# Interaction network on 8 cores: products read the second list from PSUM, squares are made in PSUM, and the fourth list is selected earlier

**Profile.** How to read it: one execution, slowest core, us unless ns; L and a number is a source line. 1 busy time by engine, 2 the same in 40 slices (tenths; PEclk the granted TensorE clock), 3 DMA queues, 4 the chain that set the end, 5 groups by cost and what they waited for, 6 DMA issues and landing times.

```text
span 88.2 us, 1653 instructions; the slowest of 8 cores (87.9 to 88.2 us)
## 1 busy us (share of the span) xinstructions
PE 83.5 (95%) x493; PEld 62.8 (71%) x493; DVE 70.3 (80%) x219; ACT 53.7 (61%) x167; POOL 68.4 (78%) x77
## 2 busy tenths in 40 slices
PE   5999997998999999999999999999999999999980
PEld 5974452343886886887888888788788788878660
DVE  5176979998588998897898698699599868899521
ACT  3556179296787597378288559737828847921310
POOL 1189969999999899898798968877985896897000
PEclk9999999999999999999999999999999999999999
DMA  1988999999996000000000000000000000000010
GB/s 23 194 209 222 296 288 313 349 326 344 347 316 252 17 0 0 0 0 15 0 4 0 7 0 0 0 0 4 0 0 0 0 0 0 4 0 7 0 29 8
DMA packets 3809, 7.89 MB, mean 89 GB/s; under 512 B 714, under 2 KB 1674, under 8 KB 3672
## 3 DMA queue, kind: packets, MB, share of 16 engines
q1 hardware_dynamic: 3748, 7.69, 29.1%
q10 hardware_dynamic: 52, 0.09, 0.3%
HBM read 7.68 MB, written 0.10 MB: 88 GB/s over the span
## 4 chain that ended last, share of the span: by engine, by line
PE 84%; DVE 11%; ACT 1%; issue 1%; POOL 0%; DVEq 0%; POOLq 0%
PE vbank L351 10%; PE vbank L352 9%; PE vbank L353 9%; PE sbank L347 8%; PE sbank L349 8%; PE sbank L348 8%; DVE z L571 5%; PE vbank L375 5%; PE l1bank L317 4%; PE Sbank L369 3%; DVE zsq L581 3%; PE vbank L349 3%; PE vbank L348 3%; PE vbank L347 3%; PE l1bank L388 3%; PE vbank L388 2%
## 5 line engine op out<-in xcount | busy, mean ns | idle before, releaser
L628 DVE SCALAR_TENSOR_TENSOR acc<-vbank,xcol,acc 128x128 f32<-128x128 f32 x168 | 46.2, 343 | 6.7 <-PE vbank L353 5.8
L493 ACT ACTIVATE prod<-sbank,xcol 128x128 f32<-128x128 f32 x128 | 36.4, 370 | 17.1 <-PE sbank L349 16.9
L716 POOL TENSOR_TENSOR prod<-prod,prod 128x512 f32<-128x512 f32 x24 | 31.0, 1291 | 3.1 <-POOL prod L716 0.5
L351 PE MATMUL vbank<-w1h,x1l 128*128 128x512 f32 (+1 forms) x37 | 15.4, 417 | 0.0
L706 POOL TENSOR_TENSOR w1l<-w1raw,w1h 128x512 fp32r<-128x512 f32 (+1 forms) x10 | 14.7, 1500 | 0.5 <-ACT w1h L434 0.5
L352 PE MATMUL vbank<-w1h,x1h 128*128 128x512 f32 (+1 forms) x37 | 14.1, 380 | 0.0
L353 PE MATMUL vbank<-w1l,x1h 128*128 128x512 f32 (+1 forms) x37 | 14.1, 380 | 0.0
L347 PE MATMUL sbank<-w1h,x1h 128*128 128x512 f32 x29 | 11.4, 393 | 0.2 <-DVE x1l L585 0.2
L349 PE MATMUL sbank<-w1h,x1l 128*128 128x512 f32 x29 | 11.4, 393 | 0.0
L348 PE MATMUL sbank<-w1l,x1h 128*128 128x512 f32 x29 | 11.4, 392 | 0.0
L351 PEld LDWEIGHTS vbank<-w1h,x1l 128*128 128x128 f32 x37 | 7.0, 188 | 2.4 <-POOL w1l L706 0.4
(11 more groups left out here) (91 smaller groups left out, 113.9 us busy)
## 6 DMA issues: line engine op xcount, KB each, us to landing
w1raw<-w SPq DMA_DIRECT2D x9, 256.0 KB, 7.6
w2raw<-w SPq DMA_DIRECT2D x4, 512.0 KB, 13.8
xd<-xdiag SPq DMA_DIRECT2D x1, 1280.0 KB, 11.7
w0pair<-w SPq DMA_DIRECT2D x5, 128.0 KB, 4.3
w2raw<-w SPq DMA_DIRECT2D x1, 448.0 KB, 15.6
w0pair<-w SPq DMA_DIRECT2D x1, 256.0 KB, 5.4
w1raw<-w SPq DMA_DIRECT2D x1, 192.0 KB, 8.7
xcol<-xcols SPq DMA_DIRECT2D x1, 156.0 KB, 7.9
```

What stands on the lines that cost most here:

```text
L351: pe.matmul(out, l, wh, start=True, stop=False)
L493: op = act.activation(out[:, e * M:(e + 1) * M], sbank[k % RING][:, e * M:(e + 1) * M], ACT.Copy, scale=xcol[:, j * F + f + e:j * F + f + ...
L628: op = dve.scalar_tensor_tensor(a, src, x, a, ALU.mult, ALU.add)
L716: pool.tensor_tensor(p[:, :], o[:, :], p[:, :], ALU.add).then_inc(adds_done[j], 1)
```

**Old kernel.**

- median of 3 executions: 90.06 us (89.97 to 90.11)
- profiled execution: 89.99 us
- its span on the slowest core: 88.2 us (all cores 87.9 to 88.2)
- TensorE busy: 83.5 us (95%)
- VectorE busy: 70.3 us (80%)
- ScalarE busy: 53.7 us (61%)
- GpSimd busy: 68.4 us (78%)
- chain that ended last: PE 84%, DVE 11%, ACT 1%

**Computes.**

```python
# inputs (512, 39, 16); W0 (39*39, 128); W1, W2 (128*39, 128)
x0 = inputs
xk = inputs
outs = []
for W in (f0, f1, f2):
    b, f, d = x0.shape
    g = xk.shape[1]
    z = einsum('bfd,bgd->bfgd', x0, xk).reshape(b, f * g, d)
    cur = einsum('bpd,pm->bmd', z, W)
    outs.append(cur)
    xk = cur
return sum(concatenate(outs, axis=1), axis=-1)
```

**Modification.** Products that had list B or C as their second operand read it from the PSUM bank in which it was selected, not from the copy; the wait for the copy stays. The squares of A are written in PSUM, over A's own bank; block 0 makes them in two halves, after its fourth product. Banks are given out anew for this, so the selects of block 1 wait for other events. The fourth list of block 0 is selected before the first layer's first matmul, not after it.

```diff
-        sq = sb("sq", [SQ_ROWS, N])
...
-        list_banks = [vbank[0], sbank[0], vbank[1], sbank[1], vbank[2], sbank[2]]
+        list_banks = {
+            (0, A): vbank[0], (0, B_): sbank[0], (0, C): vbank[1], (0, D_): sbank[1],
+            (1, A): vbank[2], (1, B_): sbank[0], (1, C): vbank[1], (1, D_): sbank[2],
+        }
+        second_half = {A: sbank[2], B_: Sbank}
+        sq_banks = [vbank[0], vbank[2]]
...
         def list_bank(k, l):
-            return list_banks[SELECT_AT[k, l] % len(list_banks)]
+            return list_banks[k, l]
 
         def half_bank(l, half):
-            return (Sbank if l == B_ else l1bank) if half else list_bank(0, l)
+            return second_half[l] if half else list_bank(0, l)
...
+                if (k, l) == (1, B_):
+                    pe.wait_ge(copied, COPIED[0, B_])
                 if (k, l) == (1, C):
-                    pe.wait_ge(copied, COPIED[0, A])
+                    pe.wait_ge(z_ready, 4)
                 if (k, l) == (1, D_):
-                    pe.wait_ge(copied, COPIED[0, B_])
+                    pe.wait_ge(sq_ready, 1)
...
             select(0, C)
+            select(0, D_)
             keep_warm(vbank[2], WARM_GAP)
             layer1(0, 0)
-            select(0, D_)
             layer1(0, 1)
...
             def head_sq(k):
                 act.wait_ge(sq_ready, k + 1)
-                act.activation(zsq[:, cols_of(k)], sq[:, cols_of(k)], ACT.Copy).then_inc(sq_head_ready, 1)
+                act.activation(zsq[:, cols_of(k)], sq_banks[k][0:SQ_ROWS, :], ACT.Copy).then_inc(sq_head_ready, 1)
...
             def product(k, t):
 
                 a, b = FACTORS[t]
+                dve.wait_ge(copied, COPIED[k, a])
                 if b == D_:
                     dve.wait_ge(list_full, SELECT_AT[k, D_] + 1)
-                    other = list_bank(k, D_)[:, :]
                 else:
-                    dve.wait_ge(copied, max(COPIED[k, a], COPIED[k, b]))
-                    other = lists[:, b, cols_of(k)]
-                if (k, t) == (0, 4):
-                    dve.wait_ge(copied, COPIED[0, B_])
-                dve.tensor_tensor(z[:, t, cols_of(k)], other, lists[:, a, cols_of(k)], ALU.mult).then_inc(z_ready, 1)
+                    dve.wait_ge(copied, COPIED[k, b])
+                dve.tensor_tensor(z[:, t, cols_of(k)], list_bank(k, b)[:, :], lists[:, a, cols_of(k)],
+                                  ALU.mult).then_inc(z_ready, 1)
+
+            def half_square(half):
+
+                at = slice(half * HW, (half + 1) * HW)
+                dve.wait_ge(copied, half + 1)
+                op = dve.tensor_tensor(sq_banks[0][0:SQ_ROWS, at], half_bank(A, half)[0:SQ_ROWS, at],
+                                       lists[0:SQ_ROWS, A, at], ALU.mult)
+                if half:
+                    op.then_inc(sq_ready, 1)
 
             def square(k):
-                a = lists[0:SQ_ROWS, A, cols_of(k)]
-                dve.tensor_tensor(sq[:, cols_of(k)], a, a, ALU.mult).then_inc(sq_ready, 1)
+                dve.wait_ge(copied, COPIED[k, A])
+                bank = sq_banks[k][0:SQ_ROWS, :]
+                dve.tensor_tensor(bank, bank, lists[0:SQ_ROWS, A, cols_of(k)], ALU.mult).then_inc(sq_ready, 1)
 
             def rest_sq(k):
 
                 dve.wait_ge(sq_head_ready, k + 1)
                 out = zsq[0:F, cols_of(k)]
-                dve.tensor_tensor(out, sq[0:F, cols_of(k)], out.bitcast(F32), ALU.subtract).then_inc(sq_rest_ready, 1)
+                dve.tensor_tensor(out, sq_banks[k][0:F, :], out.bitcast(F32), ALU.subtract).then_inc(sq_rest_ready, 1)
...
             product(0, 3)
+            half_square(0)
+            half_square(1)
             product(0, 4)
             product(0, 5)
-            square(0)
             product(1, 0)
             square(1)
```

**Outcome.** Faster: a run takes 3.0% less time than it did.

| | before | changed |
|---|---|---|
| executions compared | 90.06 us (89.97 to 90.11) | 87.30 and 87.32 us |
| ratio, 95% interval | | 0.970 (0.967 to 0.972) |
| profiled execution, span of the slowest core | 89.99, 88.2 us | 87.30, 85.5 us |
| VectorE busy | 70.3 us | 67.0 us |
| GpSimd busy | 68.4 us | 64.9 us |

The median of the changed kernel's executions is 97.69 us, and that number can only be understood with the clock: in three of its executions two of the eight cores had a mean granted TensorE clock of 0.83 and ended at 96 us, while the six others ended at 85 as always; times and ratios here are of executions and cores without that.

A forecast was written before the change was run, and what follows sets the result against it. VectorE was taken to bound the kernel up to the second layer's scores, TensorE after the change. TensorE's limit cut VectorE's 2.7 us to 2.05: 90.06 - 2.05 = 88.0 us, range 87.4 to 88.9.

The forecast's parts named there:

- VectorE is done 2.7 us sooner: Block 1: PSUM operands take 1.1, 0.5 and 1.1 us off a product and two remainders, 2.7 us in all.
- The next limit is TensorE, with fourteen passes of block 1: First layer, block 1: twelve passes and two squares' passes take about 5.7 us from about 13.6; scores start near 19.3.
- GpSimd is done with its remainders 2.0 us sooner: Remainders of W1: 12.6 us instead of 14.69 if VectorE's SBUF reads caused the excess; plus about 0.2 for an earlier start.
- About 2.05 us reach the end: Scores start near 19.3 instead of 21.35; TensorE is the chain nearly throughout behind that, so the gain reaches the end.
- The wait of the scores for the last remainders of W1: Scores: the tenth remainder is ready only as TensorE asks for it; after the change GpSimd stalls nobody.
- The start of block 1: TensorE's queue between products: the fourth list's select leaves it, so block 1 starts about 0.2 us earlier.
- Block 1's stage: TensorE's first layer of block 1: about 5.7 us from about 13.6, so the scores start near 19.3.
- The rival, that GpSimd keeps its 14.69 us and eats the gain: Remainders of W1: excess not VectorE's doing; 89.8 us alone, 90.3 with the select's delay; chance of slower 0.03.
- Its other half, that the select ahead of the first layer delays all by waiting for its cast: Fourth list's select, before the first layer: everything behind comes 0.3 us later, making 90.3 us; chance of slower 0.03.

**Why the time fell, and why by more than predicted.**

**The cause.** VectorE operations with two SBUF operands and GpSimd's operations, which read SBUF, wait for each other's whole operation. On the slowest core of the kernel before, five such VectorE operations ran into GpSimd's remainders of W1: three of them took 1.77, 1.15 and 1.79 us instead of 0.67, and GpSimd's ten remainders took 14.7 us instead of 12.2. In the changed kernel each has one operand in PSUM, takes 0.67 us and delays nobody. This is shown by keeping GpSimd silent in the kernel before (its remainders of W1 cut to one column each), with VectorE reading SBUF as ever: the operations fell to 0.68 us and the span at the full clock to 85.5 us from 88.0, which is what the changed kernel takes with its fourth select put back (85.5). The change as a whole gives 85.2.

**VectorE is done 2.7 us sooner: right.** From block 1's first product to the x1 remainder VectorE took 8.10 us before (12.43 to 20.53) and 5.39 after (12.22 to 17.61).

**The next limit is TensorE, with fourteen passes of block 1: right.** I had taken them for 5.7 us; they took 5.63, and the scores start at 19.14 us on the slowest core where I had said 19.3. VectorE's saving is cut by this limit, as forecast.

**GpSimd is done with its remainders 2.0 us sooner: right in kind, too small.** I had assumed that VectorE's reads caused what the ten remainders took beyond 12.6 us. They did: 14.69 fell to 12.22 us, which is 2.47 less, and with only the products read from SBUF again it was 13.2. The 12.6 was nine times the duration of one, 1.29 us, and a short one of 1.02; the remainders follow one another a little faster than that, every 1.24 us.

**"About 2.05 us reach the end": this step failed.** The sum took the earlier start of the scores on one core, 21.35 to 19.3, for the whole gain. It put one term at nothing and held two too small.
- The wait of the scores for the last remainders of W1, put at nothing. I read the tenth remainder as ready just when TensorE asks for it, and said that GpSimd would stall nobody afterwards. But TensorE already waited there before: the ten first pieces of scores took 7.08 us on the slowest core (21.35 to 28.43) and 6.70 after. That is 0.38 us on half of the cores, 0.17 as a mean of all.
- The start of block 1. I took 0.2 us for the earlier select; block 1 starts 0.38 us sooner as a mean over the cores (13.62 to 13.24). With the select put back about 0.3 of that was lost.
- Block 1's stage. One core stood for all: on four others the square of block 1 too had waited behind GpSimd (1.77 us instead of 0.69), and TensorE idled inside block 1 rather than behind it. The stage shrank by 2.18 us as a mean (7.81 to 5.63), where my sum had 21.35 - 13.78 - 5.7 = 1.87.

Together 0.38 + 2.18 + 0.17 = 2.73 us at the eleventh piece, 2.76 in the measured time (90.06 to 87.3). From slowest core to slowest core alone, block 1 starts 0.27 us sooner (13.78 to 13.51), its stage is 1.94 shorter (7.57 to 5.63), the ten pieces 0.38 and what follows 0.11: 2.70 us of span (88.2 to 85.5). There the wait that I had put at nothing is the largest part of what 2.05 lacks. The range ended at 87.4: too narrow on the side of the gain by a tenth, since it gave room for waits that might appear and none for waits that would go.

**The rival, that GpSimd keeps its 14.69 us and eats the gain: did not happen.** Its other half, that the select ahead of the first layer delays all by waiting for its cast, neither: moved there, it gained about 0.3 us.

**What stays open.** What the squares alone are worth at the full clock was not measured (1.0 us at a granted clock of 0.81, where the whole change gives 1.73). All GpSimd operations met here both read and write SBUF, so the runs do not tell which of the two makes them wait. It is also open why, on the slowest core of the kernel before, VectorE's product at 17.01 us got in ahead of the waiting GpSimd operation while the one at 13.64 did not.

**What to carry to other kernels.**

When a VectorE operation takes two or three times as long as its neighbours of the same shape, look at its operands and at GpSimd's row in the same microseconds: two SBUF operands beside a GpSimd operation that began just before was a wait here, not work, and one operand left in PSUM ended it for both engines. Count the price on both sides; here GpSimd lost 0.5 us for each such VectorE operation, and a later stage waited for it. When a stage's wait is removed, add up also the waits downstream that hang on the other engine, those that exist already, and read more than one core before setting the size.

**What the runs showed of the hardware that was not expected.**

- Two VectorE operations in a row can pass before the waiting GpSimd operation gets in: the remainder that began at 16.50 us took 2.32 us, 1.05 over its own 1.27, for a VectorE operation that was already waiting and the one right behind it.
- The number of partitions did not matter: a VectorE operation on 39 partitions waited as long (1.79 us) as one on 128 (1.77), both of 512 columns.
- The winner is a matter of a tenth of a us: with the square at 13.03 and GpSimd at 13.05 the square took 0.69 us; on a core where GpSimd came first, by 0.1 us (12.78 to 12.88), it took 1.77. Cores of one execution differed in this and ended within 0.3 us of one another.
- The granted TensorE clock was 0.81, from some point between the 10th and the 17th us to the end, on whole pairs of neighbouring cores, while other pairs in the same execution stayed at 1.0 (spans of 96 and 85.5 us side by side).
